# The bulk products of a gated recurrence: one float32 product a step, or six bfloat16 products of split words

## The chip, the cores and the metric

The kernel runs on one core of a Trainium2 chip. The metric is the device time in microseconds (us) of one execution, taken as a median of several. The core has a matmul engine (TensorE, PE in the profile; its weight loads are shown apart as PEld), a vector engine (VectorE, DVE), an activation engine (ScalarE, ACT), a general engine (GpSimd, POOL) and a queue that only issues transfers (SyncE, SP). They run side by side and wait for each other by semaphores.

## What is computed

```python
# x (8, 256, 256): batch, time, channel; cond (8, 256)
ys = cond / sqrt(256)
d = rsqrt(einsum('bi,io->bo', ys * ys, Wm * Wm) + 1e-8)
x = x + einsum('bsi,io->bso', x * ys[:, None, :], Wm) * d[:, None, :]
Xz, Xr, Xh = x @ Wxz.T + bxz, x @ Wxr.T + bxr, x @ Wxh.T + bxh
def step(H, xs):                       # H (8, 256), 256 steps in time
    xz, xr, xh = xs
    Z = sigmoid(xz + H @ Whz.T + bhz)
    R = sigmoid(xr + H @ Whr.T + bhr)
    G = tanh(xh + (R * H) @ Whh.T + bhh)
    H = Z * H + (1 - Z) * G
    return H, H @ Whq.T + bhq
x = x + Ys                             # H starts as cond
```

## The kernel before, in words

Channels lie on the 128 partitions in KC = 2 chunks; the free dimension is time by batch, B = 8 columns for each step. So one step of the recurrence is a product with only 8 columns, and each gate needs 2 x 2 tiles of 128x128 weights.

**Setup.** The modulated linear layer runs in four groups of 512 columns: DVE makes `xs` (line 319), PE multiplies (line 439), DVE scales to `lin` (line 329), and POOL adds x to give `x1`, with two additions of 512 columns in each group (line 243). DVE and ACT split the recurrent weights into three bfloat16 parts `w_part` whose sum is the float32 value, and PE makes the input products of the first block (line 446), which read `x1` of the first group.

**Recurrence.** 256 steps, written out 64 at a time in a loop that turns four times. `j` is the step's place in its block of 16, `n` the block. The state is kept as `hidden`: for each chunk and slot 9 x 8 words, in which every third word is a state word, and the three parts of it (the word itself, what is left when its high 16 bits are taken off, and what is left after the next 16) follow each other. `high(...)` reads the upper 16 bits of float32 words as bfloat16, so a part is read with a step of 12 bytes (`h_parts`, line 132), the parts of `r_hidden`, and `high(...)` of any plain float32 array, with a step of 4 bytes. In a step PE does in this order

- R: 24 products of 8 columns (line 486, `chunk_bank<-hidden`),
- Z: 12 products of 24 columns (line 486, `z_rec_bank<-hidden`), which need nothing new and fill the time in which ACT takes the sigmoid of R (line 275) and DVE makes R * H (line 398) and its parts (lines 402 and 406),
- G: 24 products of 8 columns (line 486, `chunk_bank<-r_hidden`),
- one bulk product in float32 with 128 columns (`bulk`), which fills the time in which ACT takes the tanh (line 281) and DVE scans the new state (line 425). The new state's parts are made by lines 299 and 303.

The bulk product of j = 0 to 3 is a tile of the output layer for the block before (`out_tile`, line 452, reads `hidden` with a step of 12 bytes); those of j = 4 to 15 are the twelve tiles of the input layer for the block to come (`in_tile`, line 446, reads `x1` without gaps): gate Z first, then R and G. From j = 8 on a bias product of 64 columns follows (line 459). The trace records a float32 product as two instructions. DVE adds the output bias and x1 at j = 4 and 5 (line 386) and takes the Z gate's input products at j = 10 and 11 (line 336); SP stores a block's result. POOL has nothing to do after its last addition.

Of the kernel before, what the change touches and what calls it, by code (L numbers as in the profile page):

```python
# [5 lines left out]
def modulated_linear_then_gru(  # L6
# [37 lines left out]
    ALU = mybir.AluOpType  # L44
    ACT = mybir.ActivationFunctionType

    P = 128
    KC = x_cm.shape[1]
# [18 lines left out]
    with ctx:  # L67
        def sb(name, shape, dt=fp32):
            return ctx.enter_context(nc.sbuf_tensor(name, shape, dt))
# [9 lines left out]
        x1 = sb("x1", [P, KC, (1 + NB + 1) * BC])  # L79
        cond = sb("cond", [P, KC, B])  # L80
        w_mod = sb("w_mod", [P, KC, C])
        w_in = sb("w_in", [P, 3, KC, C])
        w_out = sb("w_out", [P, KC, C])
# [87 lines left out]
        in0_ready = sem("in0_ready")  # L171
        part_ready = sem("part_ready")
        rest_ready = sem("rest_ready")
        z_ready = sem("z_ready")
        xs_ready = sem("xs_ready")
        linp_ready = sem("linp_ready")
# [53 lines left out]
        @block.gpsimd  # L230
        def _(pool):
            nc.gpsimd.memset(minus_half[:, :, :], -0.5).then_inc(exponent_ready, 1)
            nc.gpsimd.memset(x1[:, :, 0:BC], 0.0)
            nc.gpsimd.memset(hidden[:, :, BLOCK:SLOTS - 1, 2::3], 0.0)
            nc.gpsimd.memset(x1[:, :, (1 + NB) * BC:], 0.0).then_inc(x1_ready, 1)
            pool.wait_ge(exponent_ready, 1)
            pool.wait_ge(d_sq_ready, 1)
            nc.gpsimd.tensor_tensor(d[:, :, :], d_sq[:, :, :], minus_half[:, :, :], ALU.pow).then_inc(d_ready, 1)

            for i in range(GROUPS):  # L240
                pool.wait_ge(lin_ready, i + 1)
                for k in range(KC):
                    add = nc.gpsimd.tensor_tensor(
                        x1[:, k, BC + i * GC:BC + (i + 1) * GC],
                        lin[:, k, :, :].rearrange("p t b -> p (t b)")[:, i * GC:(i + 1) * GC],
                        x[:, k, i * GC:(i + 1) * GC], ALU.add)
                add.then_inc(x1_ready, 1)

        @block.scalar
        def _(act):  # L250
# [184 lines left out]
        def _(pe):  # L435
# [18 lines left out]
                                        start=(m == 0 and k == 0), stop=True, skip_group_check=True)  # L454


            def in_bias(parity, gate, m, steps):

                return nc.tensor.matmul(pre(parity, gate, m, steps.start, steps.stop),  # L459
                                        high(bias_rows[:, :, :])[:, gate // 2, m * P:(m + 1) * P],  # L460
                                        ones[:, 0:(steps.stop - steps.start) * B], start=False, stop=True,
                                        skip_group_check=True)

            HALVES = (slice(0, BLOCK // 2), slice(BLOCK // 2, BLOCK))
            BIAS_AT = dict(zip(range(8, BLOCK), [(gate, m, half) for m in range(KC) for gate in (R, G)
                                                         for half in HALVES]))

            def bulk(j, n, p):

                m, k = j % 4 // KC, j % KC  # L470
                if j < 4:
                    if j == 0:
                        pe.wait_ge(ld_wout, 16)
                    mm = out_tile(1 - p, m, k)
                    if j == 3:
                        mm.then_inc(y_ready, 1)
                else:
                    if j == 4:
                        pe.wait_ge(x1_ready, 1 + GROUPS)
                    mm = in_tile(n + 1, 1 - p, (Z, R, G)[j // 4 - 1], m, k)  # L480
                    if j == 7:
                        mm.then_inc(z_ready, 1)

            def rec(cols, gate, m, k, wp, moving, first=False):
# [63 lines left out]
            with pe.Fori(0, ITERS) as it:  # L548
                for s in range(BODY):
                    t = it * BODY + s  # L550
                    p, j = s // BLOCK % 2, s % BLOCK
                    n = it * (BODY // BLOCK) + s // BLOCK
                    before = (s - 1) % SLOTS


                    gate_products(R, t, p, j, lambda k, lo, hi: h_parts(k, before, lo, hi),
                                  h_ready, g_ready[1], h_rest, h_rest2, pre_r)

                    pe.wait_ge(z_seeded, t + 1)
                    for m in range(KC):  # L560
                        for k in range(KC):
                            for wp in range(PARTS):
                                mm = rec(z_rec_bank[:, m * Z_GROUPS * B:(m * Z_GROUPS + PARTS) * B], Z, m, k, wp,
                                         h_parts(k, before, 0, PARTS), m == 0 and k == 0 and wp == 0)
                    mm.then_inc(rec_z, 1)

                    gate_products(G, t, p, j, rh_parts, rh_ready, r_ready[1], rh_rest, rh_rest2, pre_g)  # L570


                    bulk(j, n, p)
                    if j in BIAS_AT:
                        in_bias(1 - p, *BIAS_AT[j])

            for k in range(KC):
                pe.wait_ge(h_ready[k], T + 1)
# [44 lines left out]
```

## Time and profile before

| what | value |
|---|---|
| median of 3 runs | 682.94 us (682.35 to 683.9) |
| the profiled execution's own time | 683.9 us |
| its span | 682.0 us |
| PE busy, PEld busy | 649.7 us (95%), 612.8 us (90%) |
| DVE, ACT, POOL busy | 456.9, 201.5, 16.2 us |
| share of PE in the chain that ended last | 94% |

The rows of the sections below are from this one execution. Times are microseconds from the span's start unless marked ns. A row of the timeline joins instructions of one form that follow each other: its second number is the stretch that they cover together, and the next row can start before it ends, since matmuls are pipelined and a matmul's recorded duration holds its way through the engine. The pace of a group of n is so (stretch less one duration) / (n - 1).

### The profile page before, as it was taken

To read this page: it belongs to the slowest core of one execution; us is meant where nothing else is said; L and a number is where in the kernel's file an instruction comes from. 1 tells how busy PE (TensorE), PEld (TensorE's weight loads), DVE (VectorE), ACT (ScalarE), POOL (GpSimd) and SP (SyncE) were. 2 spreads that over 40 slices of the span, in tenths; PEclk is the share of its full clock that TensorE was granted. 3 is DMA by queue.
4 is the path that set the end of the run, shared out by engine and by line. 5 is a ranking of instruction groups with operands and counts; after the bars stand their busy time and mean duration, and the time that the engine had idled before them with its cause. 6 is when DMAs were issued, how large, how long until landed. Compare 5 with 4: busy or idle time off the path is not lost.

```text
span 682.0 us, 38427 instructions
## 1 busy us (share of the span) xinstructions
PE 649.7 (95%) x16076; PEld 612.8 (90%) x16076; DVE 456.9 (67%) x3690; ACT 201.5 (30%) x1543; POOL 16.2 (2%) x17
## 2 busy tenths in 40 slices
PE   4799999999969999999979999999996999999998
PEld 2399999999969999999978999999996999999997
DVE  3966676767647676766756667676764767676675
ACT  2033333333323333333332333333332333333332
POOL 2510000000000000000000000000000000000000
PEclk9965555555555555555555555555555555555555
DMA  7000000000000000000000000000000000000000
GB/s 258 0 11 5 3 12 3 12 4 12 4 7 12 4 11 5 3 12 4 11 7 11 5 3 12 3 12 4 12 4 7 12 4 11 5 3 12 4 11 11
DMA packets 7026, 9.32 MB, mean 14 GB/s; under 512 B 848, under 2 KB 5200, under 8 KB 6832
## 3 DMA queue, kind: packets, MB, share of 16 engines
q1 hardware_dynamic: 6288, 6.17, 2.7%
q8 instruction: 134, 2.20, 1.3%
q14 instruction: 60, 0.49, 0.2%
q10 hardware_dynamic: 544, 0.46, 0.2%
HBM read 4.40 MB, written 2.23 MB: 10 GB/s over the span
## 4 chain that ended last, share of the span: by engine, by line
PE 94%; issue 3%; DVE 2%; DMA 1%; SPq 0%; DVEq 0%; ACT 0%
PE chunk_bank L486 51%; PE z_rec_bank L486 16%; PE chunk_bank L446 12%; PE y_bank L452 6%; PE z_bank L446 6%; DMA x<-x_cm 1%; PE chunk_bank L459 1%; DVE xs L319 1%; PE r_bank L439 1%; PE chunk_bank L439 1%; PE y_bank L439 0%; DVE lin L329 0%; DVE bias_rows L360 0%; DVE r_hidden L402 0%; SPq L202 0%
## 5 line engine op out<-in xcount | busy, mean ns | idle before, releaser
L486 PEld LDWEIGHTS chunk_bank<-hidden,w_part 128*128 128x128 bf16 x6144 | 198.4, 106 | 27.5 <-issue 10.6
L486 PE MATMUL chunk_bank<-hidden,w_part 128*128 128x8 bf16 x6144 | 210.6, 173 | 9.6 <-issue 9.6
L486 PE MATMUL chunk_bank<-r_hidden,w_part 128*128 128x8 bf16 x6144 | 206.3, 169 | 0.3 <-DVE r_hidden L402 0.3
L486 PEld LDWEIGHTS chunk_bank<-r_hidden,w_part 128*128 128x128 bf16 x6144 | 184.6, 105 | 8.1 <-DVE r_hidden L402 0.4
L486 PE MATMUL z_rec_bank<-hidden,w_part 128*128 128x24 bf16 x3072 | 148.7, 201 | 6.9 <-issue 6.9
L425 DVE TENSOR_TENSOR_SCAN hidden<-scan_mul,hidden 128x24 f32<-128x24 f32 x512 | 80.8, 199 | 75.7 <-ACT hidden L281 70.3
L486 PEld LDWEIGHTS z_rec_bank<-hidden,w_part 128*128 128x128 bf16 x3072 | 123.7, 111 | 7.2 <-issue 7.2
L398 DVE TENSOR_TENSOR r_hidden<-r_bank,hidden 128x8 f32<-128x8 f32 x256 | 42.6, 166 | 127.7 <-ACT r_bank L275 127.7
L278 ACT ACTIVATE scan_mul<-z_pre 128x16 f32<-128x16 f32 x256 | 57.1, 223 | 203.8 <-DVE z_pre L410 203.8
L275 ACT ACTIVATE r_bank<-chunk_bank 128x8 f32<-128x8 f32 x256 | 41.5, 162 | 233.5 <-PE chunk_bank L486 233.5
L446 PE MATMUL chunk_bank<-x,w_in 128*128 (+1 forms) x272 | 101.4, 479 | 0.0
L281 ACT ACTIVATE hidden<-chunk_bank 128x8 f32<-128x8 f32 x512 | 72.6, 180 | 0.1
L303 DVE TENSOR_TENSOR hidden<-hidden 128x8 f32<-128x8 f32 x514 | 71.7, 171 | 0.0
L299 DVE TENSOR_TENSOR hidden<-hidden 128x8 f32<-128x8 f32 x514 | 71.6, 171 | 0.0
L402 DVE TENSOR_TENSOR r_hidden<-r_hidden 128x8 f32<-128x8 f32 x512 | 70.5, 168 | 0.0
L406 DVE TENSOR_TENSOR r_hidden<-r_hidden 128x8 f32<-128x8 f32 x512 | 70.0, 167 | 0.0
L446 PEld LDWEIGHTS chunk_bank<-x,w_in 128*128 128x128 f32 x272 | 66.5, 304 | 0.0
L410 DVE TENSOR_REDUCE z_pre<-z_rec_bank 128x16 f32<-128x64 f32 x256 | 55.5, 217 | 6.3 <-PE z_rec_bank L486 6.3
L446 PE MATMUL z_bank<-x,w_in 128*128 (+1 forms) x136 | 50.7, 479 | 1.0 <-issue 1.0
L452 PE MATMUL y_bank<-hidden,w_out 128*128 128x128 f32 x136 | 51.2, 480 | 0.0
L263 ACT ACTIVATE z_rec_bank<-z_in 128x16 f32<-128x16 f32 x256 | 47.3, 185 | 0.0
L305 DVE COPY hidden<-hidden 128x16 f32<-128x16 f32 x257 | 44.2, 172 | 0.0
(48 smaller groups left out, 304.6 us busy)
## 6 DMA issues: line engine op xcount, KB each, us to landing
out_cm<-result SPq DMA_DIRECT2D x17, 128.0 KB, 2.1
x<-x_cm SPq DMA_DIRECT2D x4, 512.0 KB, 9.9
w_rec<-w_rec_cm SPq DMA_DIRECT2D x1, 768.0 KB, 8.8
w_in<-w_in_cm SPq DMA_DIRECT2D x1, 768.0 KB, 9.9
w_mod<-w_mod_cm ACTq DMA_DIRECT2D x1, 256.0 KB, 3.1
w_out<-w_out_cm SPq DMA_DIRECT2D x1, 256.0 KB, 9.6
bias_rows<-gate_bias ACTq DMA_DIRECT2D x1, 192.0 KB, 3.2
cond<-cond_cm SPq DMA_DIRECT2D x1, 8.0 KB, 2.7
```

What stands on the lines that cost most here:

```text
L263: nc.scalar.activation(z_rec_bank[:, 0:KC * Z_GROUPS * B].rearrange("p (m g b) -> p m g b", m=KC, g=Z_GROUPS)[:, :, PARTS, :], z_in[:, par ...
L278: nc.scalar.activation(scan_mul[:, :, 2::3], z_pre[:, :, :], ACT.Sigmoid, scale=-1.0)
L281: nc.scalar.activation(hidden[:, k, (s - 1) % SLOTS, 3:3 + PART:3], pre(p, G, k, j, j + 1), ACT.Tanh).then_inc(g_ready[k], 1)
L299: nc.vector.tensor_tensor(h_word(k, slot, 1), h_word(k, slot), h_parts(k, slot, 0, 1), ALU.subtract).then_inc(h_rest[k], 1)
L303: nc.vector.tensor_tensor(h_word(k, slot, 2), h_word(k, slot, 1), h_parts(k, slot, 1, 2), ALU.subtract).then_inc(h_rest2[k], 1)
L402: nc.vector.tensor_tensor(r_hidden[:, k, 1, :], r_hidden[:, k, 0, :], rh_parts(k, 0, 1), ALU.subtract).then_inc(rh_rest[k], 1)
L406: nc.vector.tensor_tensor(r_hidden[:, k, 2, :], r_hidden[:, k, 1, :], rh_parts(k, 1, 2), ALU.subtract).then_inc(rh_rest2[k], 1)
L410: nc.vector.tensor_reduce(z_pre[:, :, :], z_rec_bank[:, 0:KC * Z_GROUPS * B].rearrange("p (m g b) -> p m b g", m=KC, g=Z_GROUPS), axis=myb ...
L425: nc.vector.tensor_tensor_scan(hidden[:, k, s % SLOTS, 0:PART], scan_mul[:, k, :], hidden[:, k, before, 2:2 + PART], 0.0, ALU.mult, ALU.ad ...
L446: return nc.tensor.matmul(pre(parity, gate, m, 0, BLOCK), w_in[:, gate, k, m * P:(m + 1) * P], x1[:, k, bass.ds((n + 1) * BC, BC)], start= ...
L452: return nc.tensor.matmul(y_bank[:, m * BC:(m + 1) * BC], w_out[:, k, m * P:(m + 1) * P], h_word(k, slice(parity * BLOCK, (parity + 1) * B ...
L486: return nc.tensor.matmul(cols, w_part[wp][:, gate, k, m * P:(m + 1) * P], moving, start=first, stop=True, skip_group_check=True)
```

## The change

Each float32 bulk product is replaced by six bfloat16 products of 128 columns: the weights and the data are each split into three parts (the word, `_rest`, `_rest2`), and of the nine pairs of parts the six largest are taken (`PRODUCTS`). There are 96 bulk products in a block of 16 steps, six a step. One of the six is issued between Z and G, with the bias product right behind it; the five others stay behind G. The order of the tiles is kept but for one thing: from j = 4 on the product ahead of G is taken from the tiles of R and G, so the 24 products of gate Z end at j = 8 instead of j = 7. The products of the first block in setup and the last block's output layer stay in float32.

The parts of the state exist already (`h_parts`). POOL makes those of the weights and of `x1`: `w_out` (512 columns, two subtractions) behind its first group's additions, `w_in` (1536 columns, two subtractions) behind the third group's, and then, in a loop of 16, those of `x1` for one block each (256 columns, two subtractions). PE waits for `bulk_parts` at the first bulk product of a block and for `x1_parts` at j = 4, ahead of G.

On PE, in the steps j = 0 to 3 (`y_bank` is the output layer's bank), there stands before:

```order
L486 MATMUL chunk_bank<-hidden,w_part 128x8 x24
L486 MATMUL z_rec_bank<-hidden,w_part 128x24 x12
L486 MATMUL chunk_bank<-r_hidden,w_part 128x8 x24
L452 MATMUL y_bank<-hidden,w_out 128x128
L529 REGISTER_ALU
```

and in the changed kernel:

```order
L535 MATMUL chunk_bank<-hidden,w_part 128x8 x24
L535 MATMUL z_rec_bank<-hidden,w_part 128x24 x12
L518 MATMUL y_bank<-hidden,w_out 128x128
L535 MATMUL chunk_bank<-r_hidden,w_part 128x8 x24
L518 MATMUL y_bank<-hidden,w_out_rest 128x128 x2
L518 MATMUL y_bank<-hidden,w_out 128x128
L518 MATMUL y_bank<-hidden,w_out_rest 128x128
L518 MATMUL y_bank<-hidden,w_out 128x128
L578 REGISTER_ALU
```

One product has moved ahead of G, and five bfloat16 products stand where one of float32 stood.

On PE, in the steps j = 9 to 15 (`x` and `x_rest` are x1 and its parts), before:

```order
L486 MATMUL z_rec_bank<-hidden,w_part 128x24 x12
L486 MATMUL chunk_bank<-r_hidden,w_part 128x8 x24
L446 MATMUL chunk_bank<-x,w_in 128x128
L459 MATMUL chunk_bank<-ones,bias_rows 128x64
L529 REGISTER_ALU
```

and in the changed kernel:

```order
L535 MATMUL z_rec_bank<-hidden,w_part 128x24 x12
L526 MATMUL chunk_bank<-x,w_in 128x128
L487 MATMUL chunk_bank<-ones,bias_rows 128x64
L535 MATMUL chunk_bank<-r_hidden,w_part 128x8 x24
L526 MATMUL chunk_bank<-x,w_in_rest 128x128 x2
L526 MATMUL chunk_bank<-x_rest,w_in 128x128
L526 MATMUL chunk_bank<-x_rest,w_in_rest 128x128
L526 MATMUL chunk_bank<-x_rest,w_in 128x128
L578 REGISTER_ALU
```

The bias product has moved with the first bulk product from behind G to ahead of it.

On POOL, in the changed kernel, where before there stood only the eight additions of line 243 (the last rows are the body of the loop of 16; `x` and `x_rest` are x1 and its parts):

```order
L252 TENSOR_TENSOR x<-lin,x 128x512 x2
L245 TENSOR_TENSOR w_out_rest<-w_out 128x512
L247 TENSOR_TENSOR w_out_rest<-w_out_rest 128x512
L252 TENSOR_TENSOR x<-lin,x 128x512 x4
L245 TENSOR_TENSOR w_in_rest<-w_in 128x1536
L247 TENSOR_TENSOR w_in_rest<-w_in_rest 128x1536
L252 TENSOR_TENSOR x<-lin,x 128x512 x2
L264 UNCONDITIONAL_BRANCH
L264 ISA
L266 ISA
L266 TENSOR_TENSOR x_rest<-x 128x2x128
```

The split of `w_in` stands ahead of the fourth group's additions, and 32 subtractions follow them.

```diff
@@ pool
+            def split_weight(w, rest, rest2, nth):
+                nc.gpsimd.tensor_tensor(rest[...], w[...], high(w[...]), ALU.subtract).then_inc(bulk_rest, 1)
+                pool.wait_ge(bulk_rest, nth)
+                nc.gpsimd.tensor_tensor(rest2[...], rest[...], high(rest[...]), ALU.subtract).then_inc(bulk_parts, 1)
+
             for i in range(GROUPS):
                 pool.wait_ge(lin_ready, i + 1)
...
                 add.then_inc(x1_ready, 1)
+                if i == 0:
+                    pool.wait_ge(ld_wout, 16)
+                    split_weight(w_out, w_out_rest, w_out_rest2, 1)
+                if i == 2:
+                    pool.wait_ge(ld_win, 16)
+                    split_weight(w_in, w_in_rest, w_in_rest2, 2)
+            pool.wait_ge(x1_ready, 1 + GROUPS)
+            with pool.Fori(0, NB) as n:
+                cols = bass.ds((n + 2) * BC, BC)
+                nc.gpsimd.tensor_tensor(x1_rest[:, :, cols], x1[:, :, cols], high(x1[:, :, :])[:, :, cols],
+                                        ALU.subtract).then_inc(x1_own, 1)
+                pool.wait_ge(x1_own, n + 1)
+                nc.gpsimd.tensor_tensor(x1_rest2[:, :, cols], x1_rest[:, :, cols], high(x1_rest[:, :, :])[:, :, cols],
+                                        ALU.subtract).then_inc(x1_parts, 1)
@@ tensor
+            PRODUCTS = ((0, 0), (1, 0), (2, 0), (0, 1), (1, 1), (0, 2))
...
+            outs, z_tiles, others = bulk_tiles("out", None), bulk_tiles("in", Z), bulk_tiles("in", R) + bulk_tiles("in", G)
+            BULK = []
+            for j in range(BLOCK):
+                for i in range(6):
+                    BULK.append((outs or (i > 0 and z_tiles) or others).pop(0))
...
+                if what == "out":
+                    if at == 0:
+                        pe.wait_ge(bulk_parts, 1)
+                    mm = nc.tensor.matmul(y_bank[:, m * BC:(m + 1) * BC], W_OUT[wp][:, k, cols],
+                                          h_parts(k, slice((1 - p) * BLOCK, (2 - p) * BLOCK), part, part + 1),
+                                          start=(first and m == 0), stop=True, skip_group_check=True)
...
                 else:
+                    if gate == R and first and m == 0:
+                        pe.wait_ge(x1_parts, n + 1)
+                    mm = nc.tensor.matmul(pre(1 - p, gate, m, 0, BLOCK), W_IN[wp][:, gate, k, cols],
+                                          X1[part][:, k, bass.ds((n + 2) * BC, BC)],
...
@@ the steps
-                    gate_products(G, t, p, j, rh_parts, rh_ready, r_ready[1], rh_rest, rh_rest2, pre_g)
-                    bulk(j, n, p)
+                    bulk(6 * j, n, p)
                     if j in BIAS_AT:
                         in_bias(1 - p, *BIAS_AT[j])
+                    gate_products(G, t, p, j, rh_parts, rh_ready, r_ready[1], rh_rest, rh_rest2, pre_g)
+                    for i in range(1, 6):
+                        bulk(6 * j + i, n, p)
```

## Rows read from the trace of the kernel before

**Rows 1.** Profile page: chain that ended last, shares of the span by line.
```profile
PE chunk_bank L486 51%; PE z_rec_bank L486 16%; PE chunk_bank L446 12%; PE y_bank L452 6%; PE z_bank L446 6%; DMA x<-x_cm 1%; PE chunk_bank L459 1%; DVE xs L319 1%; PE r_bank L439 1%; PE chunk_bank L439 1%; PE y_bank L439 0%; DVE lin L329 0%; DVE bias_rows L360 0%; DVE r_hidden L402 0%; SPq L202 0%
```

**Rows 2.** Windows: stretch, length; busy us (instructions) of PE, PEld, DVE, ACT, POOL; granted clock; DMA.
```profile
16.00:39.90 23.90, 20.05 (x187) 12.04 (x187) 19.62 (x47) 3.56 (x14) 11.57 (x8) 1.00 0.01 3
39.90:680.00 640.10, 622.30 (x15881) 596.59 (x15877) 431.08 (x3625) 194.50 (x1527) 0.00 (x0) 0.50 0.03 7
```

**Rows 3.** Timeline of PE, a step at clock 1.00 (start, stretch, group).
```profile
37.29 0.80 PE L486 MATMUL chunk_bank<-hidden,w_part 128*128 128x8 bf16 x24
37.95 0.59 PE L486 MATMUL z_rec_bank<-hidden,w_part 128*128 128x24 bf16 x12
38.44 0.80 PE L486 MATMUL chunk_bank<-r_hidden,w_part 128*128 128x8 bf16 x24
39.09 0.58 PE L452 MATMUL y_bank<-hidden,w_out 128*128 128x128 f32 x2
39.65 0.81 PE L486 MATMUL chunk_bank<-hidden,w_part 128*128 128x8 bf16 x24
```

**Rows 4.** Timeline of PE, step j = 4 at clock 0.50, without a bias product.
```profile
44.46 0.82 PE L486 MATMUL chunk_bank<-hidden,w_part 128*128 128x8 bf16 x24
45.14 0.58 PE L486 MATMUL z_rec_bank<-hidden,w_part 128*128 128x24 bf16 x12
45.63 0.81 PE L486 MATMUL chunk_bank<-r_hidden,w_part 128*128 128x8 bf16 x24
46.30 0.77 PE L446 MATMUL z_bank<-x,w_in 128*128 x2
46.87 0.49 PE L486 MATMUL chunk_bank<-hidden,w_part 128*128 128x8 bf16 x11
```

**Rows 5.** Timeline of PE, a step with a bias product at clock 0.50.
```profile
301.50 0.81 PE L486 MATMUL chunk_bank<-hidden,w_part 128*128 128x8 bf16 x24
302.17 0.58 PE L486 MATMUL z_rec_bank<-hidden,w_part 128*128 128x24 bf16 x12
302.66 0.81 PE L486 MATMUL chunk_bank<-r_hidden,w_part 128*128 128x8 bf16 x24
303.33 0.77 PE L446 MATMUL chunk_bank<-x,w_in 128*128 x2
303.90 0.26 PE L459 MATMUL chunk_bank<-ones,bias_rows 96*128 96x64 bf16 x1
303.97 0.28 PE L486 MATMUL chunk_bank<-hidden,w_part 128*128 128x8 bf16 x4
```

**Rows 6.** Timeline of DVE in the step of rows 3.
```profile
39.39 0.31 DVE L425 TENSOR_TENSOR_SCAN hidden<-scan_mul,hidden 128x24 f32<-128x24 f32 x2 [0.35 <-ACT hidden L281]
39.63 0.27 DVE L299 TENSOR_TENSOR hidden<-hidden 128x8 f32<-128x8 f32 x2
```

**Rows 7.** Views of single tiles and lines: durations in ns, least/median/longest, all at clock 1.00.
```profile
L486 PE MATMUL z_rec_bank<-hidden,w_part x12: 193/203/204, 38.0 to 38.3; 128*128 128x24 bf16 x12
...
L452 PE MATMUL y_bank<-hidden,w_out x4: 344/376/407, 36.7 to 39.3; 128*128 128x128 f32 x4
...
L446 PE MATMUL chunk_bank<-x,w_in x16: 275/275/327, 32.3 to 34.3; 128*128 128x128 f32 x16
```

**Rows 8.** Timeline of DVE in setup and in step 0.
```profile
20.61 2.35 DVE L360 TENSOR_TENSOR bias_rows<-bias_rows 32x512 f32<-32x512 f32 x2
...
35.57 0.77 DVE L402 TENSOR_TENSOR r_hidden<-r_hidden 128x8 f32<-128x8 f32 x2
...
38.42 0.28 DVE L402 TENSOR_TENSOR r_hidden<-r_hidden 128x8 f32<-128x8 f32 x2
```

**Rows 9.** Timeline of POOL: its additions.
```profile
18.39 3.31 POOL L243 TENSOR_TENSOR x<-lin,x 128x512 f32<-128x512 f32 x2 [4.89 <-DVE lin L329]
24.37 3.31 POOL L243 TENSOR_TENSOR x<-lin,x 128x512 f32<-128x512 f32 x2 [2.67 <-DVE lin L329]
31.29 4.95 POOL L243 TENSOR_TENSOR x<-lin,x 128x512 f32<-128x512 f32 x4 [3.61 <-DVE lin L329]
```

More of the change, by code:

```diff
@@ L77, in modulated_linear_then_gru @@
         x = sb("x", [P, KC, T * B])
-        x1 = sb("x1", [P, KC, (1 + NB + 1) * BC])
+        x1, x1_rest, x1_rest2 = (sb(name, [P, KC, (1 + NB + 1) * BC]) for name in ("x1", "x1_rest", "x1_rest2"))
         cond = sb("cond", [P, KC, B])
         w_mod = sb("w_mod", [P, KC, C])
-        w_in = sb("w_in", [P, 3, KC, C])
-        w_out = sb("w_out", [P, KC, C])
+        w_in, w_in_rest, w_in_rest2 = (sb(name, [P, 3, KC, C]) for name in ("w_in", "w_in_rest", "w_in_rest2"))
+        w_out, w_out_rest, w_out_rest2 = (sb(name, [P, KC, C]) for name in ("w_out", "w_out_rest", "w_out_rest2"))
         w_rec = sb("w_rec", [P, 3, KC, C])
@@ L173, in modulated_linear_then_gru @@
         rest_ready = sem("rest_ready")
+        bulk_rest = sem("bulk_rest")
+        bulk_parts = sem("bulk_parts")
+        x1_own = sem("x1_own")
+        x1_parts = sem("x1_parts")
         z_ready = sem("z_ready")
@@ L454, in out_tile @@
                                         start=(m == 0 and k == 0), stop=True, skip_group_check=True)
+            PRODUCTS = ((0, 0), (1, 0), (2, 0), (0, 1), (1, 1), (0, 2))
+            W_IN = [high(w[:, :, :, :]) for w in (w_in, w_in_rest, w_in_rest2)]
+            X1 = [high(x[:, :, :]) for x in (x1, x1_rest, x1_rest2)]
+            W_OUT = [high(w[:, :, :]) for w in (w_out, w_out_rest, w_out_rest2)]
             def in_bias(parity, gate, m, steps):
@@ L462, in in_bias, with bulk_tiles @@
                                         skip_group_check=True)
+            def bulk_tiles(what, gate):
+                return [(what, gate, m, k, i) for m in range(KC) for k in range(KC) for i in range(len(PRODUCTS))]
+            outs, z_tiles, others = bulk_tiles("out", None), bulk_tiles("in", Z), bulk_tiles("in", R) + bulk_tiles("in", G)
[3 more added lines that the diff above has]
+                    BULK.append((outs or (i > 0 and z_tiles) or others).pop(0))
@@ L464, in _, with bulk @@
             HALVES = (slice(0, BLOCK // 2), slice(BLOCK // 2, BLOCK))
-            BIAS_AT = dict(zip(range(8, BLOCK), [(gate, m, half) for m in range(KC) for gate in (R, G)
+            BIAS_AT = dict(zip(range(BLOCK - 8, BLOCK), [(gate, m, half) for m in range(KC) for gate in (R, G)
                                                          for half in HALVES]))
[L468 to L475, printed above, removed]
+            def bulk(at, n, p):
+                what, gate, m, k, i = BULK[at]
+                wp, part = PRODUCTS[i]
+                cols = slice(m * P, (m + 1) * P)
+                first = k == 0 and i == 0
+                last = k == KC - 1 and m == KC - 1 and i == 5
+                if what == "out":
[4 more added lines that the diff above has]
+                                          start=(first and m == 0), stop=True, skip_group_check=True)
+                    if last:
@@ L476, in bulk @@
                         mm.then_inc(y_ready, 1)
                 else:
[L478 to L481, printed above, removed]
+                    if gate == R and first and m == 0:
+                        pe.wait_ge(x1_parts, n + 1)
+                    mm = nc.tensor.matmul(pre(1 - p, gate, m, 0, BLOCK), W_IN[wp][:, gate, k, cols],
+                                          X1[part][:, k, bass.ds((n + 2) * BC, BC)],
+                                          start=first and (gate == R or (gate == Z and m == 0)),
+                                          stop=True, skip_group_check=True)
@@ L482, in bulk @@
+                    if gate == Z and last:
                         mm.then_inc(z_ready, 1)
```

## The prediction

> **What bounds the kernel now.** I read the chain that ended last first: nearly all of it is PE, and within PE the small products of line 486 and the bulk products of lines 446 and 452 [rows 1]. The windows then give the clock: up to 39.9 us PE had the full clock (granted 1.00, 2.4 GHz), and in the 640 us behind it half of it (0.50, 1.2 GHz), though PE was busy in 97% of that time [rows 2]. So nearly all steps run at 1.2 GHz, and I cost them there. Last I read one step of each kind on PE's timeline. A step without a bias product takes 2.41 us (44.46 to 46.87) [rows 4], one with it 2.47 (301.50 to 303.97) [rows 5], and the one whole step at full clock 2.36 (37.29 to 39.65) [rows 3]. The last is the important one: a clock twice as fast gives only 0.05 to 0.11 us, since two waits in a step belong to other engines.
>
> A step has four stretches, told by the starts of PE's groups:
> - R start to Z start: 0.68 and 0.67 us at half clock, 0.66 at full [rows 3 to 5]. These are 24 small products, one every 28 ns by 0.68 / 24.
> - Z start to G start: 0.49 in all three. Z's 12 products need about 0.43 of it, at a pace of (0.58 - 0.20) / 11 = 35 ns; the rest is a wait for ACT and DVE, some 0.06 us.
> - G start to bulk start: 0.65 to 0.67.
> - Bulk start to the next R: 0.57 with one bulk product, 0.64 with the bias product behind it, and 0.56 at full clock. At full clock PE is done early and waits: DVE's scan starts 0.30 after the bulk product and R starts with the state's first split (39.63 and 39.65) [rows 3, 6]. So the tanh and the scan want 0.56 us here, and whatever fits into it is free.
>
> **The change, part by part.** The whole question is how long a bfloat16 product of 128 columns takes. I take two prices, by how its data lie.
>
> *Data with a step of 4 bytes (all products on x1).* At 1.2 GHz 128 columns are 107 ns; the float32 record over 128 words (two of its four passes, 256 columns) keeps to 107 ns even at 2.4 GHz: its median duration is 275 [rows 7], 168 more than that. I take 107. Five are 0.53 us, which fits into the 0.56 of tanh and scan with 0.03 to spare. The sixth takes 0.107 between Z and G, where 0.06 are free: +0.05, less some 0.02, since PE then has G's first weights ready when it gets there. In a step without bias (j = 4 to 7, 64 in all) I expect 0.57 to 0.56 behind G, 0.68 to 0.66 in R, which no longer starts behind a float32 product, and +0.03 ahead of G: about -0.03 with a little from the restart of R, bounds -0.04 and +0.02. In a step with bias (j = 8 to 15, 128 in all) the stretch behind G falls from 0.64 to 0.56, and the 64 columns of the bias product (0.054 at 1.2 GHz) now lie ahead of G with nothing to hide them: -0.08 - 0.02 + 0.03 + 0.055 = -0.02, bounds -0.03 and +0.03. Together 64 x -0.03 + 128 x -0.02 = **-4.5 us** (-6 to +5). The weights of six products load beside the products before them: one load of packed weights keeps the 28 ns pace of R, which is under 107.
>
> *Data with a step of 12 bytes (the output layer, j = 0 to 3).* Z's products are such: 24 columns at a pace of 35 ns, the same at both clocks [rows 3 to 5, 7], so something other than PE's clock sets it, at 35 / 24 = 1.46 ns a column. The second sign is at full clock: the float32 record of the output layer lasts at least 344 ns where the one on gapless x1 lasts 275 [rows 7]. That is 69 more than 107 for 128 words, 176 ns in all or 1.4 ns a word. At half clock the float32 product hid this, because its two passes take 213. A bfloat16 product reads the same 128 words for one pass, and there are six of them: I take 128 x 1.45 = 185 ns. Five take 0.93 us behind G, so the next R starts 0.95 after them instead of 0.57, less the 0.02 in R and 0.04 of slower restart before: +0.32. The one ahead of G costs 0.185 - 0.06 - 0.03 = +0.095. That is +0.41 a step, in 64 steps **+26 us**; bounds +0 (107 ns, as for x1) and +29 (1.5 ns).
> The Trainium skill, "SBUF — State Buffer", section "Door 1: The DMA port swizzle", says that SBUF is read in lines of 16 bytes and that each access that goes to a new line pays, unless at least two accesses hit a line. A step of 4 bytes has four words a line and would be free, one of 12 bytes mostly one: by this rule the price is the 185 ns, without it 107, and the sum 26 us apart. The pace of Z agrees with it.
>
> *POOL's splits and the lock.* The last four additions take 1.24 us for 512 columns each [rows 9]. In step 0, where DVE's pair of line 402 came while an addition ran (31.29 to 36.24), it took 0.77 us instead of 0.28, and it ended with the addition [rows 8, 9] (36.34 and 36.24); the two bias subtractions from 20.61 on, of 512 columns each, took 2.35 us with POOL busy until 21.70. So a DVE subtraction with both operands in SBUF does not run beside a POOL addition, it waits for its end.
> The Trainium skill, same page, section "Who interferes with whom", says the same as an exclusive lock held for a whole instruction; by a plain sharing of bandwidth step 0 would have lost a part of 0.28 us, and the terms below would be about a third.
> Added POOL work at that price: w_out 2 x 1.24 = 2.5 us, w_in 2 x 3.7 = 7.5, x1 32 x 0.62 = 20.
> - w_out falls into 21.70 to 24.37, in which POOL was idle, but DVE's subtractions and `xs` of that time queue behind it and PE behind them: the recurrence starts about **+1.4 us** later (0 to 2.5).
> - w_in and the fourth group's additions (10 us in four instructions) begin just ahead of step 0. Its DVE line 402 waits for the first w_in subtraction, 402's second or 406 for the next, and so on; G can't end before. One DVE operation or two pass between two POOL instructions. If two, step 0 ends with the second w_in subtraction, some 6 us late, if one, with the additions, 9 late. I take **+7 us** (3 to 9).
> - The 32 splits of x1 (0.62 us each, 0.15 between) run through the next steps. Ten DVE operations of a step (lines 402, 406, 425, 299, 303, two each) want the lock, in three groups, and PE waits at each group's end. The first group of four meets one POOL instruction half done and one or two whole ones, 0.9 to 1.5 us, the other group of four as much, the two scans 0.3 to 0.9: 2.2 to 4 us a step. A step then lasts 5.5 us and lets some six splits through, so this goes on for five or six steps: 5.5 x 3.2 = **+18 us** (8 to 24).
> Nothing else waits: the x1 parts of block 0 are done long before step 4 comes to its `x1_parts`, and the later ones are hundreds of us early. The z tiles end at j = 8, one step ahead of DVE's j = 10.
>
> **The sum** against the profiled execution's 683.9: 683.9 + 26 - 4.5 + 1.4 + 7 + 18 = 731.8. That execution was 1.0 above the median, so **731 us**, about 7% slower.
>
> **The rivals.**
> - *PE gets the full clock.* The steps have more columns to stream: six times 128 where four times 128 stood. Then the two free stretches take what they hold: a step is 2.36 less some 0.02, so a bias step gives 0.11 more, a plain one 0.06, and an output step only the 0.04 of R and G, as 1.46 ns a column is not the clock's: 128 x 0.11 + 64 x 0.06 + 64 x 0.04 = -20 us, 711. Against it stands that the clock fell after two steps of dense small products and stayed down for 640 us at 97% busy [rows 2]. The Trainium skill, "TensorE: Matmul & The Clock Gate", Part 1, "What's actually happening", says that a busy PE is given 2.4 GHz and an idle one 1.2; by that alone the steps would have run at 2.4 before, and the windows show that they did not. Chance 0.14.
> - *The lock costs little,* because DVE's queued operations slip through between POOL's instructions: 8 us instead of 26, 713. For it: a wait lies between a split's two halves. Chance 0.12.
> - *The output products run at PE's pace,* 107 ns: no +26 but -2, 703. Against it both signs of rows 7. Chance 0.09.
> - *Faster after all: the full clock makes the bulk work free everywhere.* The place is the stretch ahead of G and the one behind it, in all 256 steps. It needs the full clock and reads of 12 bytes at its pace (53 ns): then all steps take 2.34, which gives 64 x 0.07 + 64 x 0.07 + 128 x 0.13 = 26 us. The lock's cost is set against it, and decides: below 24 us it is faster, with 10 it is 667. Chance 0.05, and 0.02 that the two meet within 0.2% of no change, about what a measurement of this kernel can tell.
> - *Reads with a step of 4 bytes are slow too:* five more products of 187 in 192 steps, +80 us. No row shows such a read of many columns. Chance 0.04.
>
> **How the numbers follow.** The forecast holds 0.54. Slower are all cases but the one above: 0.93, same 0.02, faster 0.05. The low end takes in the full clock and the output products at 107, 703; the high end the upper bounds of the lock (+9) and of the steps (+10), 749. Left out are the faster case and the slow 4-byte reads.
>
> **What would show it.** Right: output-layer products about 185 ns apart and output steps of 2.8 us; steps with bias at 2.45 and without at 2.38; granted clock 0.50; DVE lines 402 and 299 stretched beside POOL up to about 70 us, with step 0 some 7 us longer, and nothing of it later. Wrong: output steps near 2.4, x1 steps well over 2.5, a clock of 1.00, or steps 1 to 6 at their usual length with POOL running.

## The result, and the profile after

| what | before | after |
|---|---|---|
| median | 683.15 us (4 runs, 682.35 to 683.9) | 712.76 us (4 runs, 712.17 to 713.28) |
| ratio after to before | | 1.0441, 95% interval 1.0423 to 1.0459 |
| span of the profiled execution | 682.0 us | 711.9 us |
| PE, POOL busy | 649.7, 16.2 us | 672.9, 43.8 us |
| first step to last step | 34.46 to 674.17 | 33.88 to 703.98 |

The changed kernel is slower by 29.6 us. The recurrence alone is 30.4 us longer (670.1 us from the first to the last step's start, 639.7 before).

The windows of the changed kernel (stretch, length, busy us and instructions of PE, PEld, DVE, ACT, POOL, granted clock, DMA) answer to [rows 2]:

```profile
16.00:39.90 23.90, 18.11 (x123) 10.25 (x121) 20.88 (x29) 2.45 (x8) 19.00 (x12) 0.86 0.01 3
39.90:710.00 670.10, 647.02 (x16964) 604.95 (x16960) 443.10 (x3642) 209.58 (x1533) 20.12 (x33) 0.50 0.03 7
```

The clock in the recurrence is the same half as before, 0.50, with six bfloat16 products in a step where there was one in float32. So the steps can be compared at one clock. The 0.86 of the first window holds a stretch of setup at 0.50, from 26.6 to 30.0 us. The first of the three kinds is an output step (j = 2), which is compared with the output steps before at 2.41 us. PE's timeline:

```profile
90.29 0.81 PE L535 MATMUL chunk_bank<-hidden,w_part 128*128 128x8 bf16 x24
90.96 0.58 PE L535 MATMUL z_rec_bank<-hidden,w_part 128*128 128x24 bf16 x12
91.37 0.34 PE L518 MATMUL y_bank<-hidden,w_out 128*128 128x128 bf16 x1
91.54 0.80 PE L535 MATMUL chunk_bank<-r_hidden,w_part 128*128 128x8 bf16 x24
92.20 0.51 PE L518 MATMUL y_bank<-hidden,w_out_rest 128*128 128x128 bf16 x2
92.53 0.36 PE L518 MATMUL y_bank<-hidden,w_out 128*128 128x128 bf16 x1
92.71 0.36 PE L518 MATMUL y_bank<-hidden,w_out_rest 128*128 128x128 bf16 x1
92.88 0.36 PE L518 MATMUL y_bank<-hidden,w_out 128*128 128x128 bf16 x1
93.06 0.30 PE L535 MATMUL chunk_bank<-hidden,w_part 128*128 128x8 bf16 x5
```

The products stand 0.18 us apart (92.53, 92.71, 92.88, 93.06), the five behind G take 0.86 us, the one ahead of G makes Z to G 0.58 instead of 0.49, and the step lasts 2.77. Next, a step without bias product (j = 4) and then one with it (j = 8), both of the changed kernel; they answer to [rows 4] and [rows 5]:

```profile
95.82 0.81 PE L535 MATMUL chunk_bank<-hidden,w_part 128*128 128x8 bf16 x24
96.49 0.57 PE L535 MATMUL z_rec_bank<-hidden,w_part 128*128 128x24 bf16 x12
96.89 0.27 PE L526 MATMUL chunk_bank<-x,w_in 128*128 x1
96.98 0.81 PE L535 MATMUL chunk_bank<-r_hidden,w_part 128*128 128x8 bf16 x24
97.65 0.27 PE L526 MATMUL z_bank<-x,w_in 128*128 x1
...
98.20 0.25 PE L535 MATMUL chunk_bank<-hidden,w_part 128*128 128x8 bf16 x3
...
105.38 0.82 PE L535 MATMUL chunk_bank<-hidden,w_part 128*128 128x8 bf16 x24
106.05 0.59 PE L535 MATMUL z_rec_bank<-hidden,w_part 128*128 128x24 bf16 x12
106.47 0.27 PE L526 MATMUL chunk_bank<-x_rest,w_in_rest 128*128 x1
106.55 0.26 PE L487 MATMUL chunk_bank<-ones,bias_rows 96*128 96x64 bf16 x1
106.61 0.81 PE L535 MATMUL chunk_bank<-r_hidden,w_part 128*128 128x8 bf16 x24
...
107.83 0.33 PE L535 MATMUL chunk_bank<-hidden,w_part 128*128 128x8 bf16 x6
```

Without bias, Z to G is 0.49, as before: the product ahead of G is free. Five products behind G end with the tanh and the scan, 0.55. With bias, Z to G is 0.56. The steps last 2.38 and 2.45.

By the medians of each place j, averaged over the places of a kind: output steps 2.77 instead of 2.41 (+0.357, in 64 steps +22.8 us), steps without bias 2.390 instead of 2.408 (-1.2 us), with bias 2.447 instead of 2.469 (-2.8 us).

The rest is at the start. POOL's timeline in the changed kernel (the loop's rows go on in the same rhythm until 63.2), which answers to [rows 9], and DVE's in one of the steps that it meets (lines 322, 326, 425 and 429 are the lines 299, 303, 402 and 406 of before):

```profile
32.72 2.75 POOL L245 TENSOR_TENSOR w_in_rest<-w_in 128x1536 f32<-128x1536 f32 x1
35.54 2.76 POOL L247 TENSOR_TENSOR w_in_rest<-w_in_rest 128x1536 f32<-128x1536 f32 x1
38.26 2.49 POOL L252 TENSOR_TENSOR x<-lin,x 128x512 f32<-128x512 f32 x2
...
59.02 0.63 POOL L266 TENSOR_TENSOR x_rest<-x  x1
59.82 0.61 POOL L269 TENSOR_TENSOR x_rest<-x_rest  x1 [0.17 <-POOL x_rest L266]
```

```profile
58.38 0.71 DVE L322 TENSOR_TENSOR hidden<-hidden 128x8 f32<-128x8 f32 x2
59.01 0.66 DVE L326 TENSOR_TENSOR hidden<-hidden 128x8 f32<-128x8 f32 x2
...
60.35 0.68 DVE L425 TENSOR_TENSOR r_hidden<-r_hidden 128x8 f32<-128x8 f32 x2
60.95 0.28 DVE L429 TENSOR_TENSOR r_hidden<-r_hidden 128x8 f32<-128x8 f32 x2
```

Pairs of DVE operations that take 0.28 us alone [rows 6, 8] take about 0.7 beside POOL; the pair at 60.95, which falls into POOL's pause, still takes 0.28. In step 0 the second subtraction of `w_in` (35.54 to 38.30) holds DVE's line 429, and PE waits for it with the last products of G:

```profile
35.52 2.80 DVE L429 TENSOR_TENSOR r_hidden<-r_hidden 128x8 f32<-128x8 f32 x2
...
38.38 0.29 PE L535 MATMUL chunk_bank<-r_hidden,w_part 128*128 128x8 bf16 x5 [2.40 <-DVE r_hidden L429]
```

Steps 0 to 7 last 5.77, 4.60, 3.14, 3.90, 3.77, 3.34, 3.59 and 3.18 us, together 10.7 more than the same places later on (step 0 of the kernel before had lost 0.4 too). From step 8 on nothing of it is left. The recurrence starts 17.25 us behind POOL's first addition and 16.07 before, so setup lost 1.2. Not all of that is the splits': in five later runs with the same splits and a clock of 1.00 all through setup it starts 16.80 behind, 0.7 more than before. In the trace above PE's eight products of line 462 for the fourth group fell into the stretch at 0.50 and took 5.40 us, where in all five of those runs, and in the kernel before, they took 3.70. One later run had such a stretch too (26.7 to 33.5 us, in the run with steps of 12 to 64 bytes): there they took 6.63 us, and the recurrence started 18.50 behind.

### The profile page after: what moved, and what is told of

Its sections match the earlier page's. It is cut to its first block, busy times and chain, and to the rows that moved or that the text cites. A ratio compares the mean times of both kernels' runs of the same rounds, so it can differ in the third digit from the quotient of the medians.

```text
span 711.9 us, 40676 instructions
## 1 busy us (share of the span) xinstructions
PE 672.9 (95%) x17100; PEld 619.7 (87%) x17100; DVE 471.0 (66%) x3690; ACT 215.8 (30%) x1543; POOL 43.8 (6%) x53
## 4 chain that ended last, share of the span: by engine, by line
PE 90%; DVE 5%; issue 3%; DMA 1%; ACT 1%; DVEq 0%; SPq 0%; ACTq 0%
PE chunk_bank L535 45%; PE z_rec_bank L535 15%; PE chunk_bank L526 12%; PE y_bank L518 9%; PE z_bank L526 6%; DMA x<-x_cm 1%; PE chunk_bank L487 1%; DVE xs L342 1%; DVE hidden L448 1%; PE chunk_bank L462 1%; DVE r_hidden L425 1%; DVE lin L352 0%; PE r_bank L462 0%; DVE bias_rows L383 0%; DVE hidden L322 0%
## 5 line engine op out<-in xcount | busy, mean ns | idle before, releaser
L535 PEld LDWEIGHTS chunk_bank<-hidden,w_part 128*128 128x128 bf16 x6144 | 194.7, 104 | 45.2 <-issue 11.5
L535 PE MATMUL chunk_bank<-hidden,w_part 128*128 128x8 bf16 x6144 | 210.9, 173 | 13.6 <-issue 10.7
L535 PE MATMUL chunk_bank<-r_hidden,w_part 128*128 128x8 bf16 x6144 | 208.7, 169 | 3.4 <-DVE r_hidden L429 2.9
L535 PEld LDWEIGHTS chunk_bank<-r_hidden,w_part 128*128 128x128 bf16 x6144 | 199.8, 106 | 4.3 <-DVE r_hidden L429 3.2
L448 DVE TENSOR_TENSOR_SCAN hidden<-scan_mul,hidden 128x24 f32<-128x24 f32 x512 | 84.1, 205 | 90.2 <-ACT hidden L304 87.8
L429 DVE TENSOR_TENSOR r_hidden<-r_hidden 128x8 f32<-128x8 f32 x512 | 73.9, 173 | 0.0
L425 DVE TENSOR_TENSOR r_hidden<-r_hidden 128x8 f32<-128x8 f32 x512 | 73.1, 171 | 0.0
L322 DVE TENSOR_TENSOR hidden<-hidden 128x8 f32<-128x8 f32 x514 | 73.0, 174 | 0.0
L326 DVE TENSOR_TENSOR hidden<-hidden 128x8 f32<-128x8 f32 x514 | 73.0, 174 | 0.0
L526 PE MATMUL chunk_bank<-x_rest,w_in 128*128 x256 | 67.7, 306 | 0.0
L518 PE MATMUL y_bank<-hidden,w_out 128*128 128x128 bf16 x192 | 67.3, 352 | 0.0
L518 PE MATMUL y_bank<-hidden,w_out_rest 128*128 128x128 bf16 x192 | 55.3, 349 | 0.0
L526 PE MATMUL chunk_bank<-x,w_in_rest 128*128 x256 | 50.6, 286 | 0.0
```

The lines of the kernel that those rows point to most:

```text
L322: nc.vector.tensor_tensor(h_word(k, slot, 1), h_word(k, slot), h_parts(k, slot, 0, 1), ALU.subtract).then_inc(h_rest[k], 1)
L326: nc.vector.tensor_tensor(h_word(k, slot, 2), h_word(k, slot, 1), h_parts(k, slot, 1, 2), ALU.subtract).then_inc(h_rest2[k], 1)
L425: nc.vector.tensor_tensor(r_hidden[:, k, 1, :], r_hidden[:, k, 0, :], rh_parts(k, 0, 1), ALU.subtract).then_inc(rh_rest[k], 1)
L429: nc.vector.tensor_tensor(r_hidden[:, k, 2, :], r_hidden[:, k, 1, :], rh_parts(k, 1, 2), ALU.subtract).then_inc(rh_rest2[k], 1)
L448: nc.vector.tensor_tensor_scan(hidden[:, k, s % SLOTS, 0:PART], scan_mul[:, k, :], hidden[:, k, before, 2:2 + PART], 0.0, ALU.mult, ALU.ad ...
L518: mm = nc.tensor.matmul(y_bank[:, m * BC:(m + 1) * BC], W_OUT[wp][:, k, cols], h_parts(k, slice((1 - p) * BLOCK, (2 - p) * BLOCK), part, p ...
```

## The experiments

Times are compared with the kernel before, run on the same chip (medians 681.7 to 682.4 us in these runs). The changed kernel's 712.76 us goes with a median of 683.15, so small distances from it are better taken from the ratios.

**Which read is slow.** The output steps' six products read another array, with a step of its own in each of the four steps (j = `at // 6`):

```diff
+            WORDS = (1, 2, 3, 4)
+            w_mod_bf = w_mod[:, :, :].rearrange("p k c -> p (k c)").bitcast(bf16)
...
-                                          h_parts(k, slice((1 - p) * BLOCK, (2 - p) * BLOCK), part, part + 1),
+                                          w_mod_bf[:, 1:1 + 254 * WORDS[at // 6] + 1:2 * WORDS[at // 6]],
```

> The changed kernel, but the six output-layer products of the steps j = 0, 1, 2, 3 read 128 bfloat16 columns of another array (w_mod) with a step of 4, 8, 12 and 16 bytes; the output is then not the layer's. Theory (the step of the read sets the pace): at 4 bytes the products are 107 ns apart and the step lasts 2.39 us, as the input-layer steps do; at 12 bytes 178 ns and 2.77 us, at 16 bytes at least that. At 8 bytes there are two words to a line of 16 bytes: by the Trainium skill's rule of two accesses a line it is free, 2.39; if the cost rose with the bytes it would be near 2.6. One time of about 701 us. Rival (the output layer's bank or weights are slow, not the read): all four steps last 2.77 and the time is 713.

The time was 707.28 us (one execution), and the four steps lasted 2.40, 2.43, 2.74 and 3.08 (medians of 15 or 16). It is 6 over the expected 701, which had counted the steps with 16 bytes like those with 12: 16 x 0.31 = 5. The last two products of each step, with 4, 8, 12 and 16 bytes in turn, on PE's timeline:

```profile
88.06 0.31 PE L520 MATMUL y_bank<-w_mod,w_out_rest 128*128 128x128 bf16 x1
88.16 0.31 PE L520 MATMUL y_bank<-w_mod,w_out 128*128 128x128 bf16 x1
...
90.52 0.30 PE L520 MATMUL y_bank<-w_mod,w_out_rest 128*128 128x128 bf16 x1
90.64 0.30 PE L520 MATMUL y_bank<-w_mod,w_out 128*128 128x128 bf16 x1
...
93.14 0.36 PE L520 MATMUL y_bank<-w_mod,w_out_rest 128*128 128x128 bf16 x1
93.32 0.35 PE L520 MATMUL y_bank<-w_mod,w_out 128*128 128x128 bf16 x1
...
96.11 0.41 PE L520 MATMUL y_bank<-w_mod,w_out_rest 128*128 128x128 bf16 x1
96.34 0.41 PE L520 MATMUL y_bank<-w_mod,w_out 128*128 128x128 bf16 x1
```

The pace is 107, 118, 174 and 229 ns. The bank, the layout of the weights and the place are the same in all four, so the rival falls and the step of the read is the cause. It is not the array `hidden` either: 12 bytes apart give 174 ns from `w_mod` and 176 from `hidden`. The output steps with 4 bytes are as fast as the input steps.

**What law the read follows.** The same with `WORDS = (3, 6, 8, 16)` on `x`:

> As the run with steps of 4, 8, 12 and 16 bytes, whose five products behind G came 107, 118, 174 and 229 ns apart, but with 12, 24, 32 and 64 bytes from x. Theory A (each new line of 16 bytes costs 1.8 ns: 0.5, 0.75 and 1 line a column gave 118, 174, 229): from 16 bytes on each column is a new line, so 24, 32 and 64 bytes stay at 229 ns and the steps at 3.08 us. Theory B (the cost goes with the bytes passed over, 14.4 ns for each): 346, 460 and 920 ns. The time is about 718 us by A, and 753 by B.

12 bytes gave 2.76 us a step, 24 and 32 bytes 3.08 and 3.10, 64 bytes 3.02; the pace is 227 ns at 24 bytes, 233 at 32 and 218 at 64. Theory A holds, B falls. The time was 727.95 us (one execution) and not 718: three of four output steps are 0.31, 0.33 and 0.25 us over 2.77, which is 14 us in 16 steps of each, on 712.8; the figure in the expectation had left two of the three out. So a bfloat16 read costs about 1.8 ns for each line of 16 bytes that it comes to, 128 x 1.8 = 230 ns when each column is on a new one, and less in the share of new lines: 0.75 of it at 12 bytes, 172, and 0.5 at 8 bytes, 115. The Trainium skill, "SBUF — State Buffer", section "Door 1: The DMA port swizzle", which names the line of 16 bytes and the penalty for each new one, agrees. Where it calls two accesses to a line enough for full rate, the measurement decides: 118 ns at 8 bytes against 107 at half clock.

**The output layer alone undone.**

```diff
-                    bulk(6 * j, n, p)
+                    if j >= 4:
+                        bulk(6 * j, n, p)
...
+                    if j < 4:
...
+                        mm = out_tile(1 - p, j // KC, j % KC)
...
```

> The changed kernel with the output layer back in float32, one product behind G in the steps j = 0 to 3, nothing ahead of G there; the input layer stays in bfloat16 parts, POOL's splits stay. Theory (reads with a step of 12 bytes are what the steps j = 0 to 3 pay): these 64 steps fall from 2.77 to 2.41 us, -22.8 us: 690 us, 1.0% over the kernel before, which is the lock's 10 us less 3 of the input-layer steps. Rival (the extra time of these steps is mostly that of the product ahead of G): only some 0.1 us a step comes back, 706.

It was 691.02 us, ratio 1.0123 (1.0102 to 1.0144). The output steps are back at 2.41. What remains over the kernel before is the lock and setup (12.1 and 0.7 us in this trace), less the 4 us that the input steps win. One output step on PE's timeline:

```profile
92.53 0.83 PE L535 MATMUL chunk_bank<-hidden,w_part 128*128 128x8 bf16 x24
...
94.36 0.77 PE L475 MATMUL y_bank<-hidden,w_out 128*128 128x128 f32 x2
94.94 0.21 PE L535 MATMUL chunk_bank<-hidden,w_part 128*128 128x8 bf16 x1
```

The float32 product reads the same words with the same step of 12 bytes and takes 0.58, as it did before the change.

**The splits taken away.**

```diff
-                    split_weight(w_out, w_out_rest, w_out_rest2, 1)
...
-                    split_weight(w_in, w_in_rest, w_in_rest2, 2)
...
-            with pool.Fori(0, NB) as n:
...
-            W_IN = [high(w[:, :, :, :]) for w in (w_in, w_in_rest, w_in_rest2)]
...
+            W_IN = [high(w[:, :, :, :]) for w in (w_in, w_in, w_in)]
...
```

`X1` and `W_OUT` are changed in the same way, and PE waits for the arrays themselves instead of for their parts.

> The changed kernel without any of POOL's splits: the weights' and x1's second and third parts are read from the first parts' place, so the input and output layers are not exact. Theory (DVE's two-operand subtractions wait for POOL's): the first eight steps fall from 3.1 to 5.8 us to 2.77 and 2.39, which is 10 us, and the recurrence starts about 1 us earlier: 701.5 us, all other steps as they are. Rival (the first steps are slow for another reason, such as the start of the loop or PE's waits for parts): 711 or more with step 0 still over 4 us.

It was 703.26 us, ratio 1.0312 (1.0293 to 1.033), 9.5 us under the changed kernel, or 8.8 by the two ratios; by its trace the first eight steps gave back 10.3 and setup 1.2. Step 0 fell from 5.77 to 3.15, steps 1 to 3 to 2.73 to 2.76, steps 4 to 7 to 2.37 to 2.40, and setup was at 16.07 again.

**The splits added to the kernel before,** with its PE program as it was:

> The kernel before with POOL's splits of w_out, w_in and x1 added and nobody reading their results. Theory (the lock between POOL and DVE): the first eight or nine steps are longer by 10 to 11 us together, setup by about 1: 694.5 us, ratio 1.017. Rival (idle engines' work is free, since PE reads none of it): 683, ratio 1.000.

It was 694.67 us, ratio 1.0196 (1.0179 to 1.0214): 13 us for work whose results nobody reads, 12.0 of them in steps 0 to 7 and 0.7 in setup. Its steps 0 to 7 last 6.22, 4.41, 3.34, 3.62, 4.06, 3.33, 3.61 and 3.17 us. In step 7, the last with POOL at work, PE waits in the middle of R for a DVE split:

```profile
62.36 1.03 PE L512 MATMUL chunk_bank<-hidden,w_part 128*128 128x8 bf16 x19
63.65 0.30 PE L512 MATMUL chunk_bank<-hidden,w_part 128*128 128x8 bf16 x5 [0.26 <-DVE hidden L329]
```

Both runs, one that takes the splits away and one that adds them alone, say the same, and the rivals of both fall.

**Where DVE gets through.** POOL's loop is reordered so that no subtraction waits for the one just before it:

```diff
-            with pool.Fori(0, NB) as n:
...
+            first_rest(slice(2 * BC, 3 * BC))
+            with pool.Fori(0, NB - 1) as n:
+                first_rest(bass.ds((n + 3) * BC, BC))
+                pool.wait_ge(x1_own, n + 1)
+                second_rest(bass.ds((n + 2) * BC, BC))
...
```

`first_rest` and `second_rest` are the two subtractions of the loop before; the last block's second one stands behind the loop.

> The changed kernel with POOL's loop reordered so that a subtraction never waits for the one just before it: the first of block n + 1, then the second of block n. POOL's 0.17 us pauses between the two halves go. Theory (DVE gets through in the pauses between POOL's instructions): the 32 splits take 18 instead of 22 us, but each lets fewer DVE operations through, so each step in them is 1.6 to 3 us longer instead of 1.1, and the first steps cost as much as before or more: 712 to 720 us. Rival (DVE passes at each end of a POOL instruction, pause or not, and what counts is POOL's total time): 4 us less POOL time in the recurrence gives back about half of it, 710.5.

It was 714.51 us, ratio 1.0461 (1.0444 to 1.0479). The intervals of this ratio and of the changed kernel's overlap, so the times alone don't decide; the steps do. Steps 1 to 5 last 5.38, 4.61, 4.61, 4.08 and 3.12 us, 1.7 more each than later ones, where the changed kernel's steps 1 to 7 were 1.1 more each (0.8 to 1.2 in five other traces with the same POOL program). PE's timeline in one of them, with a wait at each of R's splits, and then the two pairs of splits on DVE's:

```profile
52.09 0.33 PE L543 MATMUL chunk_bank<-hidden,w_part 128*128 128x8 bf16 x6 [0.24 <-DVE hidden L456]
52.62 0.30 PE L543 MATMUL chunk_bank<-hidden,w_part 128*128 128x8 bf16 x4 [0.21 <-DVE hidden L330]
53.21 0.39 PE L543 MATMUL chunk_bank<-hidden,w_part 128*128 128x8 bf16 x8 [0.28 <-DVE hidden L334]
```

```profile
51.95 0.69 DVE L330 TENSOR_TENSOR hidden<-hidden 128x8 f32<-128x8 f32 x2
52.60 0.63 DVE L334 TENSOR_TENSOR hidden<-hidden 128x8 f32<-128x8 f32 x2
```

Of each pair one operation waits for a whole POOL subtraction (line 330's first, 0.61 us); the other takes 0.16 us where one subtraction ends and the next begins (line 330's second, at 52.49). So an operation gets through at each end of a POOL instruction, as the rival says, but a whole pair only in a pause. That half of the saved POOL time comes back falls: POOL works 3.5 us less (18.6 instead of 22.1), and steps 1 to 5 lose 8.7 us together, where steps 1 to 7 lost 7.7 with the pauses, and 5.7 to 8.7 in the five other traces. Whether the reordering costs anything by itself these traces don't show.

**Where the sixth product and the bias stand.** All six products and the bias product behind G:

```diff
-                    bulk(6 * j, n, p)
-                    if j in BIAS_AT:
-                        in_bias(1 - p, *BIAS_AT[j])
...
-                    for i in range(1, 6):
+                    for i in range(6):
                         bulk(6 * j + i, n, p)
+                    if j in BIAS_AT:
+                        in_bias(1 - p, *BIAS_AT[j])
```

> The changed kernel with all six products and the bias product behind G, nothing between Z and G. Theory (a product ahead of G fills a wait that is there anyway): ahead of G the output steps get 0.09 us back, the input steps without bias nothing, those with bias 0.07; behind G each pays one product more and what stuck out of tanh and scan: 0.18, 0.12 and 0.19 us. Together +0.09 x 64 + 0.12 x 64 + 0.12 x 128 = +29 us, 741. Rival (PE's total work is what counts, and where it stands doesn't matter): 712 to 715.

It was 727.06 us, ratio 1.0657 (1.0636 to 1.0677): the theory's direction and half its size. The output steps are at 2.85, as expected. The steps without bias are at 2.43 and those with it at 2.49, +0.04 each and not +0.12. The stretch behind G in a step without bias, from the first bulk product to the next R:

```profile
100.08 0.27 PE L526 MATMUL chunk_bank<-x,w_in 128*128 x1
...
100.68 0.27 PE L535 MATMUL chunk_bank<-hidden,w_part 128*128 128x8 bf16 x3
```

Six products take 0.60 behind G, of which 0.55 were covered, so only 0.05 sticks out; the expectation had charged the whole product and a restart besides. The rival (place doesn't matter) is wrong by 12 us or more.

This run also sets the six products against the float32 product in the same place, with the bias product behind both: 2.43 and 2.49 against 2.41 and 2.47 before. By themselves the six products on x1 are 0.02 us a step slower. What the changed kernel wins in its input steps, 0.02, comes from the place: 0.04 a step for one product, and with it the bias product, ahead of G.

**The kernel before, with only the bias product moved.** At j = 9 to 15 it stands between Z and G:

```diff
+                    if j in BIAS_AT and j > 8:
+                        in_bias(1 - p, *BIAS_AT[j])
                     gate_products(G, t, p, j, rh_parts, rh_ready, r_ready[1], rh_rest, rh_rest2, pre_g)
...
-                    if j in BIAS_AT:
+                    if j == 8:
                         in_bias(1 - p, *BIAS_AT[j])
```

> The kernel before with one edit: the bias product of the steps j = 9 to 15 stands ahead of G instead of behind the float32 product (at j = 8 it stays, since that step's bulk product clears the bank first). Theory: ahead of G there are some 0.06 us to fill, and 64 columns at 1.2 GHz are 0.054; behind G the float32 product alone ends with tanh and scan. Each of the 112 steps falls from 2.467 to 2.41 us: -6.3 us, 676.8 us, ratio 0.991. Rival (PE is the bound everywhere, so moving work changes nothing): 683, ratio 1.000.

It was 676.32 us, ratio 0.9914 (0.9899 to 0.9929). Then all eight of them, where at j = 8 the bias product clears the bank:

> The kernel before with all eight bias products ahead of G: at j = 8 the bias product, not the first input tile of gate R, is the one that clears the bank. Theory (ahead of G there is room for 64 columns): the last 16 steps of 2.485 fall to 2.415 as the other 112 did, -1.1 us against the version with seven of them ahead: 675.2 us, ratio 0.990. Rival (the step j = 8 is long for another reason, the change of the tiles): 676.3, ratio 0.991.

It was 675.49 us, ratio 0.9897 (0.988 to 0.9914). The eighth moved its 16 steps from 2.485 to 2.407, as expected; the two versions' intervals overlap. This is the fastest version of the study: 0.9 to 1.2% faster than the kernel before, with no new instruction. A step of it with a bias product, against [rows 5]:

```profile
55.08 0.83 PE L486 MATMUL chunk_bank<-hidden,w_part 128*128 128x8 bf16 x24
55.77 0.59 PE L486 MATMUL z_rec_bank<-hidden,w_part 128*128 128x24 bf16 x12
56.19 0.22 PE L459 MATMUL chunk_bank<-ones,bias_rows 96*128 96x64 bf16 x1
56.26 0.81 PE L486 MATMUL chunk_bank<-r_hidden,w_part 128*128 128x8 bf16 x24
56.92 0.78 PE L446 MATMUL chunk_bank<-x,w_in 128*128 x2
57.49 0.27 PE L486 MATMUL chunk_bank<-hidden,w_part 128*128 128x8 bf16 x3
```

Z to G is 0.49 with the bias product in it, and the step is 2.41 like the steps without one. It is shorter than the changed kernel's step with bias (2.45): there the room ahead of G holds the bias product and a bulk product, and is overfull by 0.06.

## Why the prediction was right, and where it was not

The direction and the causes were right, and the time lies within the range, 18 us below the forecast of 731. Most of the miss is one term, the lock. The measured 712.8 is the time of the rival "the lock costs little", 713, which had a chance of 0.12, and what that rival names came true: operations slip through in the wait between a split's two halves. The range held the result by some luck: its low end was set by two other rivals, which did not come true.

- **Output steps,** +0.41 each and +26 us forecast: measured +0.357 and +22.8. The mechanism is shown by the runs with other steps and by the one with the output layer in float32. The price was 176 ns and not 185: of the two signs the float32 record's (1.4 ns a word) was the better. That Z's pace of 35 ns holds a small product's own floor too, R's being 28, is a guess that no run tested.
- **Input steps,** -4.5 us forecast: measured -4.0, in part by luck. The terms named for a step without bias, -0.01 behind G, -0.02 in R and +0.03 ahead of G, add up to nothing and not to the -0.03 that went into the sum. Measured it is -0.02: the product ahead of G cost nothing at all (Z to G 0.49 before and after), and the 0.01 that R won was lost again between G's start and the bulk products. In a step with bias R won nothing (0.67 before and after); -0.09 behind G and +0.06 ahead of it make the -0.02. And the gain isn't that of the products, as the run with all six behind G shows: they cost 0.02 and their place gives back 0.04.
- **Setup,** +1.4 forecast: +1.2 in the profiled execution, of which 0.7 is the splits' and 0.5 goes with its stretch at half clock.
- **The step that failed is the size of the lock's terms: +7 for w_in and the additions, +18 for the x1 splits, 25 us together.** Measured 10.2, steps 0 to 7 taken together and step 0's old loss off (2.6 in step 0 and 7.7 in the steps 1 to 7, each a little under the lower bound that its term had, 3 and 8); in five other traces with the same POOL program it is 8.3 to 12.1. Three things were wrong in it. First, POOL's price: a subtraction of w_in over 1536 columns takes 2.75 us and not 3.7, so 8 us of POOL lay in front and not 10. Second, and more: I let each group of DVE operations meet half a POOL instruction and then one or two whole ones. In the trace a pair waits about 0.4 us once, and not at all when it falls into the pause of 0.17 us: 1.1 us a step in seven steps and not 3.2 in five or six. Without the pauses it is 1.7 a step, still half of 3.2. That PE had slack for a part of it is likely and not measured. Third, the count: by its own figures, 0.62 + 0.15 a split, a step of 5.5 us lets seven splits through and not six, so the 32 last 4.5 steps and the term would be 14 us. The rival's 8 us for lock and setup together was nearer to the measured 11 than the forecast's 26.
- **The full clock** did not come: 0.50 for 670 us. What it would have given was not tried.
- The low end of 703 rested on the full clock or on fast output reads. Neither came true.

## What to carry to other kernels

An idle stretch of 0.06 us in every step can be worth more than another form of the work: moving one small product into it won 1%, while six bfloat16 products in place of one float32 product cost 0.02 us a step in the same place, and 0.44 where their data lie 12 bytes apart. When a change alters a product and moves it too, try the move alone. Before a float32 product is split, look at how its moving data lie: the float32 product took 0.57 to 0.58 us on data of either kind, and each of the six bfloat16 products pays for a wide step anew. Why the float32 product hides it no run shows. And work put on an idle engine isn't free if it shares something with one on the path; where it must run there, keep its instructions short with pauses between them.

## What the runs showed of the hardware

- A bfloat16 matmul of 128 columns at half clock takes 107, 118, 174, 229, 227, 233 and 218 ns with data 4, 8, 12, 16, 24, 32 and 64 bytes apart. From 8 bytes on that is 1.7 to 1.8 ns for each new line of 16 bytes, and no more for wider steps.
- Weights with a step of 4 bytes held up no product: 107 ns apart with six of them in a row.
- Behind G, from its start to the next R, a float32 product of 128 columns took 0.57 us at half clock whether its data were gapless or 12 bytes apart; six bfloat16 products took 0.60 with data 4 bytes apart and 1.03 with 12.
- A DVE operation with two operands in SBUF waits for the end of POOL's subtraction (up to 2.72 us beside one of 2.76); one gets through where two subtractions meet, and a pair in a pause of 0.17 us. POOL itself was hardly delayed: its instructions in the loop took 0.61 to 0.66 us.
- A GpSimd subtraction over 1536 columns runs at 1.8 ns a column (2.75 us), one over 256 at 2.4 (0.61 us), like the additions over 512 (1.24 us); those over 512, in setup, took 1.37 and 1.48 us.
